# A two-layer MoE and attention kernel: opening of the first routing reordered, four experts' weights no longer stored in split form, three stores moved to another queue

## The chip, the cores and the metric

The kernel runs on one core of one Trainium2 chip. The metric is device time in microseconds (us) of one execution. Engines are named as in the profile: PE (TensorE), DVE (VectorE), ACT (ScalarE), POOL (GpSimd), SP (SyncE). SP, ACT and POOL also issue DMA transfers, each on a queue of its own: SP on q1, ACT on q10, POOL on q0.

## The reference

`x` is 8 x 256 x 256 (2048 tokens of 256 values). The program computes

```
x = x + 0.5 * ffn(layernorm(x))
x = x + attention(layernorm(x))        # 16 heads of 16
x = x + 0.5 * ffn(layernorm(x))        # the same weights again
ffn(t_in): t = rmsnorm(t_in) * norm_w
           logits = t @ gate_w.T + gate_b;  top 4 of 16 experts, softmax over the 4
           h = t @ w1[e].T + b1[e];  a = min(h[0::2], 7);  b = clip(h[1::2], -7, 7)
           y = (a * sigmoid(1.702 a) * (b + 1)) @ w2[e].T + b2[e]
           t_in + sum over the 4 of gate * y
```

Each token goes to 4 of 16 experts, 8192 rows in all. With these inputs the first layer's experts have 5 5 5 5 5 4 5 4 5 4 4 5 4 4 6 5 tiles of 128 rows (75), numbered from 0 in the order of the experts; expert 4 starts at tile 20, expert 8 at 38, expert 11 at 51.

## The kernel before

**Weights in two halves.** A weight in float32 is used as two float32r parts, high and low. `w_raw[e]` in DRAM holds the 128 x 1536 weights of expert e (768 KB: 1024 columns of w1, 512 of w2). Splitting one expert (class `Split`, lines 324 to 386) is three ACT instructions that write the high parts (`high`, line 362), then three DVE instructions that write the low parts (`low`, lines 370 and 372). `store` (line 377) sends both halves (1536 KB) to `w_split[e]` in DRAM. Experts 0 to 3 are split in place in the ring `w` of four buffers, from which the experts are computed; experts 4 to 15 pass through three stage buffers, buffer (e - 4) mod 3. `load` (line 353) of an expert into a stage buffer waits until the store of the expert three before it has landed. After this, every use loads from `w_split`, both in the first layer (experts 4 to 15) and in the second (0 to 15).

**First routing** (`route`, from line 389; 0 to about 120 us). Tokens go in 8 groups of 256. Per group: ACT writes the normalised rows (`rows_made`), PE turns them, ACT copies (`turned`), PE computes logits; DVE does `choice` (top 4), `orders`, `weights` (needs ACT's `ex`, the exponentials), `slots`; POOL then issues 8 indirect DMAs (line 586) that scatter the rows to their experts' regions in DRAM. DVE's order is written out by hand: choice, orders, weights, slots, then the low parts of one expert, `add_biases` of the group before, and the low parts of the second expert if the group has two (`SHARE` = 2 2 2 1 2 1 1 1 experts for the 8 groups, taken from `ORDER`). ACT's is: ex, the high part of the first expert, `turned` of the next group, the high part of the second expert, residual, gates, `rows_made` two groups ahead. SP's queue carries loads and stores of weights in a fixed order; a waiting instruction on it holds all behind it.

In the opening, DVE's first instruction adds 1 to half of the first-layer biases `b_raw` (line 235), and ACT waits for it before its own first activation; then come the statistics of group 0, those of the other 7 groups, their inverse roots on POOL (line 577), and the shifts (`norm_shift`, line 480). Only then does DVE do `choice(0)`.

**Experts** (`experts`, from line 700; about 124 to 350 us and 645 to 855 us). 80 tiles are computed in pairs. DVE's instruction `hb` (line 939) is the first after a tile's hidden matmuls, so its start marks the tile's progress. `y` (line 908) is the second matmul, three pairs later. SP feeds the ring in a strict sequence: `next_first(e)` waits until all tiles of expert e-4 have passed `hb`, issues two 512 KB transfers of w1's halves and a 256 KB broadcast of the bias (lines 737, 732), and waits for their landing (line 748); then `next_second(e-3)` does the same for w2's halves (lines 743, 753). In the first layer SP also issues, before this sequence, the stores of experts 0 to 3; ACT and DVE split experts 12 to 15 inside the loop (`IN_LOOP`), and ACT issues the stores of 12, 13, 14 and 15 at steps 1, 3, 5 and 7 and the load of 15 at step 3.

**Second layer's routing** is part of `attention` (from line 1100). When the scores are done, SP loads both halves of experts 0 to 3 from `w_split` (`early_loads`). At the end, DVE writes the tile table, and goes on to `routed_biases` of the last three groups (line 1762). These alternate with PE and ACT on one bank: PE turns the gates of a group (line 1497) once DVE has added the biases of the group before, ACT copies (`routed_gates`, line 1955), PE multiplies (line 1506), DVE adds. After its last `routed_gates` ACT loads the table for Sigmoid (line 2020), and then fetches the rows `tb` of the first tiles (line 990) once all scattered rows have landed.

## Time and profile before

| what | value |
|---|---|
| median of 3 runs | 880.05 us (879.92, 880.05, 1363.88) |
| the profiled execution | 885.99 us, of which the profile's span is 884.3 us |
| busy | PE 683.8 (77%), DVE 608.2 (69%), POOL 462.3 (52%), ACT 422.9 (48%) |
| moved by DMA | 198.54 MB, mean 225 GB/s |

Three stages share the span: first routing and experts (0 to about 355 us), attention with the second routing (about 365 to 642), second experts and the combination (642 to 884). PE is busy nearly all the time in both expert loops and little in both routings. The shares of the whole span therefore say little about an edit in one stage; the views below are cut by stage. A view of stretches gives start:end, length, the busy us of PE, PEld (weight loads), DVE, ACT and POOL, the granted TensorE clock, the busy share of the 16 DMA engines and GB/s. A timeline gives start and length in us, engine, line, operation, written <- read, and in brackets the idle time before it with what ended it; SPq and ACTq are DMA issues. `hb` rows of a timeline are counted from the first, which is tile 0.

### The profile page before, as it was taken

How to read it: one execution, taken by the hardware profiler on the slowest of the kernel's cores; microseconds unless marked ns; L12 is line 12 of the kernel's file. 1: busy time of each engine (PE TensorE's matmuls, PEld its weight loads, DVE VectorE, ACT ScalarE, POOL GpSimd, SP SyncE). 2: the span in 40 equal slices, each digit the busy share in tenths (PEclk: the TensorE clock that was granted, in tenths of full speed). 3: DMA queues.
4: the chain of work that ended last, by engine and by line, in shares of the span. 5: the costliest groups of instructions: out<-in, count | busy, mean ns of one | idle time of the engine just before them, and what ended most of it. 6: DMA issues, size and time to landing. Idle time of an engine off the chain costs nothing.

```text
span 884.3 us, 17212 instructions
## 1 busy us (share of the span) xinstructions
PE 683.8 (77%) x4630; PEld 543.5 (61%) x4630; DVE 608.2 (69%) x1465; ACT 422.9 (48%) x903; POOL 462.3 (52%) x450
## 2 busy tenths in 40 slices
PE   1536437899999999158898898987279999999990
PEld 1324225678888788046676676655158888788870
DVE  3859716777777777335778877776557777677767
ACT  1646214555555555223666666654125555555550
POOL 3657752556665666442234534334716666656671
PEclk9999998999999999656999999988579999999995
DMA  7699988977887761444344323318846777877765
GB/s 307 249 404 347 363 299 334 333 274 230 273 271 250 234 207 54 150 171 143 143 144 157 137 103 131 121 48 311 297 153 198 232 247 259 256 250 226 249 214 211
DMA packets 88569, 198.54 MB, mean 225 GB/s; under 512 B 13136, under 2 KB 37984, under 8 KB 86432
## 3 DMA queue, kind: packets, MB, share of 16 engines
q1 hardware_dynamic: 48160, 124.29, 39.9%
q0 software_dynamic: 13872, 40.01, 12.2%
q10 hardware_dynamic: 26448, 33.14, 12.0%
q8 instruction: 45, 0.74, 0.3%
q14 instruction: 44, 0.36, 0.1%
HBM read 108.61 MB, written 72.01 MB: 204 GB/s over the span
## 4 chain that ended last, share of the span: by engine, by line
PE 28%; DVE 15%; DMA 7%; issue 4%; POOL 2%; SPq 1%; ACT 1%; DVEq 0%; ACTq 0%
PE s_psT L886 8%; DVE s_a_nm L1619 4%; DMA s_e_own_bias<-b_first 4%; PE s_psG L908 4%; PE s_psG L1339 3%; PE s_psS L1367 2%; DMA s_e_own_w<-w_split 2%; POOL rows L1282 2%; PE s_psO L1402 2%; DVE all_x L2064 2%; PE s_psS L853 1%; PE s_psG L1352 1%; PE s_psS L867 1%; PE s_psT L1383 1%; PE s_psT L1387 1%
## 5 line engine op out<-in xcount | busy, mean ns | idle before, releaser
L1052 POOL DMA_INDIRECT kbuf<-f_e_ys,f_e_place x80 | 83.6, 1045 | 75.6 <-ACT f_e_ys L999 68.6
L886 PE MATMUL f_bank<-f_e_w,f_e_th 128*128 x320 | 118.7, 470 | 3.9 <-issue 3.0
L1052 POOL DMA_INDIRECT kbuf<-s_e_own_ys,s_e_own_place x80 | 81.8, 1023 | 73.4 <-ACT s_e_own_ys L999 66.1
L886 PE MATMUL s_psT<-s_e_own_w,s_e_own_th 128*128 x320 | 116.6, 465 | 1.8 <-ACT s_e_own_th L1024 0.9
L1619 DVE TENSOR_REDUCE s_a_nm<-s_psS 128x4 f32<-128x1024 f32 x64 | 78.3, 1223 | 45.6 <-PE s_psS L1367 45.4
L1282 POOL DMA_INDIRECT rows<-s_a_row,s_a_slot_i x64 | 62.3, 974 | 86.5 <-DVE s_a_slot_i L1747 69.8
L939 DVE TENSOR_TENSOR s_e_own_hb<-s_psT,s_e_own_bias 128x512 f32<-128x512 f32 x80 | 55.3, 691 | 49.9 <-PE s_psT L886 49.8
L939 DVE TENSOR_TENSOR f_e_hb<-f_bank,f_e_bias 128x512 f32<-128x512 f32 x80 | 55.1, 689 | 44.8 <-PE f_bank L886 44.5
L586 POOL DMA_INDIRECT rows<-f_r_row,f_r_slot_i x64 | 63.2, 987 | 31.0 <-issue 18.9
L886 PEld LDWEIGHTS f_bank<-f_e_w,f_e_th 128*128 128x128 f32 x320 | 62.5, 195 | 25.6 <-issue 6.8
L1884 ACT ACTIVATE s_a_pT<-s_psT 128x1024 f32<-128x1024 f32 x62 | 63.3, 1021 | 27.6 <-PE s_psT L1387 27.4
L886 PEld LDWEIGHTS s_psT<-s_e_own_w,s_e_own_th 128*128 128x128 f32 x320 | 61.8, 193 | 22.9 <-issue 3.6
L1058 POOL TENSOR_TENSOR f_e_bc<-f_e_bc,f_e_am 128x512 f32<-128x512 f32 x40 | 53.7, 1342 | 22.9 <-DVE f_e_bc L970 21.9
L1058 POOL TENSOR_TENSOR s_e_own_bc<-s_e_own_bc,s_e_own_am 128x512 f32<-128x512 f32 x40 | 51.9, 1298 | 20.3 <-DVE s_e_own_bc L970 19.4
L853 PE MATMUL f_bank<-all_ident,f_e_tb 128*128 128x128 f32 x160 | 44.7, 283 | 19.5 <-DMA f_e_tb<-rows 19.5
L886 PE MATMUL f_bank<-f_e_w,f_e_tl 128*128 x160 | 58.1, 445 | 0.0
L886 PE MATMUL s_psT<-s_e_own_w,s_e_own_tl 128*128 x160 | 57.2, 439 | 0.0
L908 PE MATMUL f_bank<-f_e_w,f_e_ah 128*128 x320 | 51.8, 284 | 2.4 <-SPq L753 2.3
L908 PE MATMUL s_psG<-s_e_own_w,s_e_own_ah 128*128 x320 | 51.9, 284 | 2.1 <-SPq L753 2.1
L908 PEld LDWEIGHTS f_bank<-f_e_w,f_e_ah 128*128 128x128 f32 x320 | 46.6, 189 | 6.3 <-issue 3.0
L908 PEld LDWEIGHTS s_psG<-s_e_own_w,s_e_own_ah 128*128 128x128 f32 x320 | 46.4, 188 | 6.1 <-issue 2.7
L867 PE MATMUL f_bank<-all_ident,f_e_ac 128*128 128x128 f32 x160 | 43.1, 276 | 7.5 <-DVE f_e_al L947 7.5
(332 smaller groups left out, 1784.7 us busy)
## 6 DMA issues: line engine op xcount, KB each, us to landing
s_e_own_w<-w_split SPq DMA_DIRECT2D x32, 512.0 KB, 4.6
w_split<-stage SPq DMA_DIRECT2D x8, 1536.0 KB, 10.8
f_e_w<-w_split SPq DMA_DIRECT2D x24, 512.0 KB, 5.2
f_e_tb<-rows ACTq DMA_DIRECT2D x80, 144.0 KB, 3.0
s_e_tb<-rows ACTq DMA_DIRECT2D x80, 144.0 KB, 3.0
stage<-w_raw SPq DMA_DIRECT2D x11, 768.0 KB, 11.3
s_a_part<-kbuf SPq DMA_DIRECT2D x8, 1024.0 KB, 5.7
s_a_qs<-s_a_qk SPq DMA_DIRECT2D x32, 256.0 KB, 2.6
```

The lines of the kernel that those rows point to most:

```text
L586: pool.indirect_dma_start(out=rows[:, :], out_offset=bass.IndirectOffsetOnAxis(ap=slot_i[i][:, t, k:k + 1], axis=0), in_=row[i][:, t, :], ...
L853: last = pe.transpose(psT[:, j, k * P:(k + 1) * P], tb[:, (2 * p + j) % (2 * RING), k * P:(k + 1) * P], c["ident"][:, :])
L867: last = pe.transpose(psA[:, j, k * P:(k + 1) * P], ac[:, p % 2, j, k * P:(k + 1) * P], c["ident"][:, :])
L886: last = pe.matmul(psH[j][:, :], left[:, p % 2, j, k * P:(k + 1) * P], w[:, bass.ds(buf, 1), h, k * I2:(k + 1) * I2], start=n == 0, stop=n ...
L908: last = pe.matmul(psY[j][:, 0:D], left[:, p % 2, j, k * P:(k + 1) * P], w[:, bass.ds(buf, 1), h, o:o + D], start=n == 0, stop=n == len(pa ...
L939: dve.tensor_tensor(hb[:, j, :], psH[j][:, :], bias[:, bass.ds(buf, 1), :].rearrange("p a n -> p (a n)"), ALU.add).then_inc(s_hb, 1)
L1052: pool.indirect_dma_start(out=kbuf[:, :], out_offset=bass.IndirectOffsetOnAxis(ap=place[:, n:n + 1], axis=0), in_=ys[:, n, :], in_offset=N ...
L1058: pool.tensor_tensor(bc[:, b, :, :], bc[:, b, :, :], am[:, b, :, :], ALU.mult).then_inc(s_u, 1)
L1282: pool.indirect_dma_start(out=rows[:, :], out_offset=bass.IndirectOffsetOnAxis(ap=slot_i[i][:, t, k:k + 1], axis=0), in_=row[i][:, t, :], ...
L1339: last = pe.matmul(psG[0][:, o * S:(o + 1) * S], wp[:, wh, k, k0 + o * P:k0 + (o + 1) * P], xp[:, xh, k, :], start=k == 0 and (wh, xh) == ...
L1619: dve.tensor_reduce(nm[:, b % 2, :, :, j].rearrange("p t o -> p o t"), src, X_AXIS, ALU.max, negate=True).then_inc(s_mx, 1)
L1884: act.activation(to, score_bank(n)[:, :], ACT.Exp).then_inc(s_e, 1)
```

## The change

- `first_biases` is taken apart: its load is issued by ACT at the same place, but DVE's addition comes after the statistics of all groups, and ACT's store of the result after the high parts of the second expert.
- ACT runs one Exp on a constant before its first real activation. DVE does `choice(0)` before `norm_shift` of groups 1 to 7.
- The order of the splits is 4 5 6 7 8 0 9 10 1 11 2 3 12 ..., and ACT makes the high parts of a group's experts at the end of the previous group's turn, those of experts 4 and 5 in the opening.
- SP loads all of 4 5 6 0 1 2 3 first; from then on it issues store(e) and then load(e+3), which goes into the same stage buffer.
- Experts 0 to 3 are not stored. In the second layer SP loads their raw weights (768 KB instead of 1536 KB each) and the biases, and ACT and DVE split them again: ACT 0 before and 1 to 3 after its pad rows, before the last two `routed_gates`; DVE all four after the tile table, before the last three `routed_biases`.
- The stores of 13, 14 and 15 go from ACT's queue (steps 3, 5, 7) to SP's queue, ahead of the loads of experts 8, 11 and 14. The store of 12 and the load of 15 stay on ACT.

```diff
 class Split:
-    ORDER = (4, 5, 6, 0, 7, 8, 1, 9, 10, 2, 11, 3, 12, 13, 14, 15)
+    FIRST = (4, 5, 6, 7, 8, 0, 9, 10, 1, 11, 2, 3, 12, 13, 14, 15)
+    SECOND = (0, 1, 2, 3)
...
 # route, sync
-        for e in (4, 5, 6, 0, 1):
+        for e in (4, 5, 6, 0, 1, 2, 3):
             split.load(sp, e)
+        split.store(sp, 4)
+        split.load(sp, 7)
+        split.store(sp, 5)
+        split.load(sp, 8)
         sp.wait_ge(s_bias, 16)
         first_biases(sp)
-        split.store(sp, 4)
-        split.load(sp, 2)
-        split.store(sp, 5)
-        split.load(sp, 7)
-        split.load(sp, 3)
         for e in range(6, 12):
             split.store(sp, e)
-            split.load(sp, e + 2)
-        split.load(sp, 14)
+            split.load(sp, e + 3)
...
 # route, vector
         norm_stats(range(GPT, TT))
+        dve.wait_ge(s_raw, 16)
+        dve.tensor_scalar(raw[:, I1:I2], raw[:, I1:I2], 1.0, None, ALU.add).then_inc(s_one_more, 1)
         all_there(dve)
...
-        norm_shift(range(GPT, TT), 2)
         for g in range(NG):
             choice(g)
+            if g == 0:
+                norm_shift(range(GPT, TT), 2)
...
 # route, scalar
+        act.dma_start(raw[:, :], b_raw[:, 0:I2]).then_inc(s_raw, 16)
+        all_there(act, False)
+        act.activation(junk_s[:, :], c["zero"][:, 0:1], ACT.Exp)
         rows_made(0)
+        split.high(act, in_cycle[0][0])
         turned(0)
+        split.high(act, in_cycle[0][1])
+        act.wait_ge(s_one_more, 1)
+        act.dma_start(b_first, raw[:, :]).then_inc(s_bias, 16)
         rows_made(1)
         for g in range(NG):
             act.wait_ge(s_diff, g + 1)
             act.activation(ex[:, :, :], diff[:, :, :], ACT.Exp).then_inc(s_ex, 1)
-            for e in in_cycle[g][:1]:
-                split.high(act, e)
             if g + 1 < NG:
                 turned(g + 1)
-            for e in in_cycle[g][1:]:
-                split.high(act, e)
             residual(g)
             gates(g)
             if g + 2 < NG:
                 rows_made(g + 2)
+            if g + 1 < NG:
+                for e in in_cycle[g + 1]:
+                    split.high(act, e)
...
 # experts, sync
     def early_loads(sp):
         for e in range(NBUF):
-            load_first(sp, e)
-            load_second(sp, e)
+            split.load(sp, e)
+        first_biases(sp)
...
-            sp.wait_ge(s_tb[0], 32)
-            for e in range(NBUF):
-                split.store(sp, e)
...
-    STORES = {1: 12, 3: 13, 5: 14}
+    STORES_SP = {8: 13, 11: 14, 14: 15}
...
         for e in range(NBUF, NE):
+            if first_layer and e in STORES_SP:
+                split.store(sp, STORES_SP[e])
             next_first(e)
...
 # experts, scalar
-            if split is not None and s == 7:
-                split.store(act, 15)
...
-                if s in STORES:
-                    split.store(act, STORES[s])
-                if s == 3:
-                    split.load(act, 15)
+            if first_layer and s == 1:
+                split.store(act, 12)
+            if first_layer and s == 3:
+                split.load(act, 15)
...
 # attention, vector, behind the tile table
+        for e in range(4):
+            again.low(dve, e)
         for g in (b - 2, b - 1, b):
             routed_biases(g)
...
 # attention, scalar
+        again.high(act, 0)
         act.wait_ge(routed.s_ends, 1)
         pad_rows(act, m.phase, table, rows, c, routed.s_pad, FIRST, some=range(NE // 2, NE))
+        for e in range(1, 4):
+            again.high(act, e)
         routed_gates(b - 1)
         routed_gates(b)
```

## Rows read from the trace of the kernel before

**Rows 1.** Busy us (x instructions) by stretch, then clock, DMA share, GB/s
```profile
31.00:62.00 31.00, 10.71 (x46) 7.16 (x44) 19.67 (x68) 12.30 (x25) 22.37 (x23) 1.00 1.01 395
125.00:150.00 25.00, 18.09 (x67) 12.76 (x65) 14.80 (x26) 9.07 (x15) 5.58 (x5) 0.92 1.02 404
```

**Rows 2.** Timeline of POOL, first routing: start us, us, what, idle before
```profile
29.10 1.27 POOL L586 DMA_INDIRECT rows<-f_r_row,f_r_slot_i  x1 [5.06 <-DVE f_r_slot_i L534]
...
67.12 1.21 POOL L586 DMA_INDIRECT rows<-f_r_row,f_r_slot_i  x1 [7.04 <-DVE f_r_slot_i L534]
...
117.26 0.96 POOL L586 DMA_INDIRECT rows<-f_r_row,f_r_slot_i  x1 [0.30 <-issue]
```

**Rows 3.** Waits of POOL to 125 us: us in total, times, longest
```profile
POOL rows L586 <- issue: 18.9, 62, 0.3
```

**Rows 4.** Timelines of DVE and POOL, opening of the first routing
```profile
9.45 0.28 DVE L235 TENSOR_SCALAR f_b_raw<-f_b_raw 16x256 f32<-16x256 f32 x1 [9.45 <-DMA f_b_raw<-b_raw]
...
18.53 4.79 POOL L577 TENSOR_TENSOR f_r_root<-f_r_var,all_minus_half 128x28 f32<-128x28 f32 x1 [6.45 <-DVE f_r_var L474]
...
26.36 0.15 DVE L517 TENSOR_REDUCE f_r_den<-f_r_ex 128x2 f32<-128x8 f32 x1
...
28.63 0.17 DVE L534 CAST f_r_slot_i<-f_r_slot_k 128x8 int32<-128x8 f32 x1
```

**Rows 5.** Timelines of SP's queue and ACT, weights in the first routing
```profile
30.75 0.32 SPq L377 DMA_DIRECT2D w_split<-stage  x1
...
36.87 0.33 SPq L353 DMA_DIRECT2D stage<-w_raw  x1
...
76.05 1.33 ACT L362 ACTIVATE stage<-stage,all_nw 128x512 fp32r<-128x512 f32 x2 [2.68 <-DMA stage<-w_raw]
```

**Rows 6.** The splits' instructions by tile: ns min/median/max, first and last start
```profile
L362 ACT ACTIVATE stage<-stage,all_nw x24: 704/710/725, 24.8 to 172.3; 128x512 fp32r<-128x512 f32 x24
L370 DVE SCALAR_TENSOR_TENSOR stage<-stage,all_nw x24: 735/746/764, 28.7 to 173.1; 128x512 fp32r<-128x512 f32 x24
L372 DVE TENSOR_TENSOR stage<-stage x12: 677/680/691, 30.0 to 175.7; 128x512 fp32r<-128x512 f32 x12
```

**Rows 7.** Timelines, first expert loop: stores, hb of tiles 0, 19, 79, a stall
```profile
124.13 3.34 SPq L377 DMA_DIRECT2D w_split<-f_e_w  x4
...
130.33 0.69 DVE L939 TENSOR_TENSOR f_e_hb<-f_bank,f_e_bias 128x512 f32<-128x512 f32 x1 [3.61 <-PE f_bank L886]
...
139.76 0.47 PE L853 MATMUL f_bank<-all_ident,f_e_tb 128*128 128x128 f32 x1 [3.39 <-DMA f_e_tb<-rows]
...
191.66 0.68 DVE L939 TENSOR_TENSOR f_e_hb<-f_bank,f_e_bias 128x512 f32<-128x512 f32 x1
...
347.06 0.69 DVE L939 TENSOR_TENSOR f_e_hb<-f_bank,f_e_bias 128x512 f32<-128x512 f32 x1 [0.23 <-PE f_bank L886]
```

**Rows 8.** Timeline of SP's queue, first loads of experts 7 and 15
```profile
192.50 0.79 SPq L737 DMA_DIRECT2D f_e_w<-w_split  x2
...
291.49 0.79 SPq L737 DMA_DIRECT2D f_e_w<-w_split  x2
```

**Rows 9.** Waits of PE from 125 to 370 us
```profile
PE f_bank L908 <- SPq L753: 2.3, 2, 1.7
```

**Rows 10.** Timelines of ACT and DVE, end of the second routing
```profile
624.27 7.33 ACTq L319 DMA_DIRECT2D rows<-all_pad  x8
...
631.95 0.68 DVE L1762 TENSOR_TENSOR all_x<-s_psR,all_x 128x512 f32<-128x512 f32 x1
...
639.08 0.20 ACT L2020 ACTIVATE s_a_junk_s<-all_zero 128x1 f32<-128x1 f32 x1
...
641.80 2.91 ACTq L990 DMA_DIRECT2D s_e_tb<-rows  x6
```

**Rows 11.** Timeline of DVE, second layer's hb of tiles 0 and 19
```profile
650.79 0.69 DVE L939 TENSOR_TENSOR s_e_own_hb<-s_psT,s_e_own_bias 128x512 f32<-128x512 f32 x1 [3.59 <-PE s_psT L886]
...
695.00 0.68 DVE L939 TENSOR_TENSOR s_e_own_hb<-s_psT,s_e_own_bias 128x512 f32<-128x512 f32 x1
```

More of the change, by code:

```diff
@@ L385, in stored, with route @@
         n, nth = self.turn(e)
-        queue.wait_ge(self.s_out[n], 16 * nth)
-def route(program, nc, m, c, there, x, table, rows, banks, routed, split, s_bias, first_biases):
+        queue.wait_ge(self.s_out[n - self.DIRECT], 16 * nth)
+def route(program, nc, m, c, there, x, table, rows, banks, routed, split, b_raw, b_first, first_biases):
     s_x_in, loaded, made, all_there, make_pick = there
@@ L428, in route @@
     SHARE = (2, 2, 2, 1, 2, 1, 1, 1)
-    done = 0
-    in_cycle = []
+    in_cycle, at = [], 0
     for n in SHARE:
-        in_cycle.append(Split.ORDER[done:done + n])
-        done += n
+        in_cycle.append(split.order[at:at + n])
+        at += n
     def since(engine, sem, value):
@@ L694, in _, with experts @@
             last.then_inc(s_b, 1)
-def experts(program, m, own, c, table, rows, kbuf, w_split, b_first, banks, routed, s_add, split=None):
+def experts(program, m, own, c, table, rows, kbuf, w_split, b_first, banks, routed, s_add, split, first_layer):
     NBUF, NY, RING, BANK, AHEADP = 4, 8, 8, 8, 4
@@ L726, in experts @@
     HID = KC * I2
[L727 to L729 removed]
+    split.ring = w
     def load_bias(sp, e, b):
@@ L926, in low_parts @@
         def low_parts(s, at):
-            if split is not None:
+            if first_layer:
                 for e, k in IN_LOOP.get((s, at), ()):
@@ L1000, in high_parts @@
         def high_parts(s, at):
-            if split is not None:
+            if first_layer:
                 for e, k in IN_LOOP.get((s, at), ()):
@@ L1185, in attention @@
     s_scat, s_nmr = routed.s_scat, m.sem("nmr")
-    early_loads, early_ready = early
+    early_loads, again = early
     s_vz = m.sem("vz")
@@ L2080, in second @@
         m_e = m.stage("e")
-        free, _, early = experts(behind, m_e, m_e.aside(shared), c, table, rows, kbuf[1], w_split, b_first, banks, routed, s_add)
+        again = Split(m.stage("w"), c, [], w_raw, w_split, Split.SECOND)
+        free, _, early_loads = experts(behind, m_e, m_e.aside(shared), c, table, rows, kbuf[1], w_split, b_first, banks, routed, s_add, again, False)
         W = GPT * D
@@ L2096, in ffn @@
     routed, behind = Routed(m, ROWS1, True), Program()
-    split = Split(m.stage("w"), c, proj.stage, w_raw, w_split)
+    split = Split(m.stage("w"), c, proj.stage, w_raw, w_split, Split.FIRST)
     m_e = m.stage("e")
-    _, first_biases, _ = experts(behind, m_e, m_e, c, table, rows, kbuf, w_split, b_first, banks, routed, s_add, split)
-    route(program, nc, m.stage("r"), c, there, x, table, rows, banks, routed, split, s_bias, first_biases)
+    _, first_biases, _ = experts(behind, m_e, m_e, c, table, rows, kbuf, w_split, b_first, banks, routed, s_add, split, True)
+    route(program, nc, m.stage("r"), c, there, x, table, rows, banks, routed, split, b_raw, b_first, first_biases)
     program.then(behind)
@@ L2121, in build @@
             proj = Projections(nc, mem, m, w_qkv, w_oT)
-            s_bias = first_biases(program, m.stage("b"), b_raw, b_first)
-            ffn(program, nc, m, c, there, x, table, rows, kbuf[0], w_raw, w_split, b_first, s_bias, proj)
+            ffn(program, nc, m, c, there, x, table, rows, kbuf[0], w_raw, b_raw, w_split, b_first, proj)
             program.run(nc)
@@ L2126, in build @@
             program, m = Program(), Memory(nc, phase, "s")
-            second(program, nc, m, c, x, table, rows, kbuf, proj, w_split, b_first, out)
+            second(program, nc, m, c, x, table, rows, kbuf, proj, w_raw, w_split, b_first, out)
             program.run(nc)
```

73 lines of the change are left out of this document (25 added, 48 removed).

## The prediction

> **What bounds the kernel now.** I read the stages first, then the one engine that sets the end of each. In the first routing the DMA engines are full [rows 1], but the end is POOL's: 64 scatters from 29.10 to 118.22 us [rows 2]. One takes 0.96 us and is followed by a 0.3 us issue gap [rows 3], so a group of 8 lasts 10.1 us and all 64 last 80.9. The rest is starvation: 7.04 us ahead of group 3 [rows 2]. In the first expert loop the stall to see is PE waiting 3.39 us for rows `tb` [rows 7], in a stretch where DMA is full and PE is busy 18.1 of 25 us [rows 1]; SP's four stores of experts 0 to 3 had been issued just before [rows 7]. The bad start is visible in `hb`: tile 19 comes 61.3 us after tile 0 in the first layer [rows 7], 44.2 us after it in the second, which stores and splits nothing [rows 11]. Later the loop is near a second limit, SP's serial sequence of loads: from expert 7's load to expert 15's it takes 99.0 us [rows 8], PE's own pace is about the same, and PE already waits for it 2.3 us in two places [rows 9]. At the end of the second routing ACT is free at 639.28 and fetches the first rows at 641.80 [rows 10]: some 2 us of slack, no more.
>
> **Part 1, the opening.** DVE no longer starts at 9.45 [rows 4] behind the bias load. The statistics can then run only as x lands, so I take 0.8 us off the start of the long root on POOL at 18.53 [rows 4] (ends: 0, if x's arrival sets it already, and 2). `choice(0)` now runs under that 4.79 us root, and DVE goes from the shift straight to orders. What then comes last is ACT's `ex` behind `rows_made(1)`; from the first step of weights to the slots is 2.44 us [rows 4]. With root end 22.5, shift 0.3, rows 1.1 and ex 0.2, first slots are at 26.7 and the first scatter at 27.0 instead of 29.10: 2.1 us earlier. The high parts of experts 4 and 5 lie under the root.
>
> **Part 2, the splits one group up.** The high parts of group 1's experts, 6 and 7, now stand ahead of `ex(1)` on ACT, and 7 shares a buffer with 4. So `ex(1)` waits for: low parts of 4 (2 x 0.75 + 0.68, overlapping to 1.95 [rows 6]) until 28.7, store of 4, load of 7, high parts of 7. A store into an empty queue took 6.1 us (30.75 to 36.87 [rows 5]); for a load of half the size on its own I take 4.3 (ends: 3, half a store; 6.1, a whole one). Expert 7 lands at 39.1, high parts end at 41.1, `ex` and slots 2.7 later, scatter at 44.2, where POOL would be free at 37.1. It starves 7.1 us, as before, only two groups earlier. From there SP repeats: load(e+3) and store(e+1) together, and wait. Between 30.75 and 76.05 the queue carried five stores and six loads, 12.6 MB in 45.3 us [rows 5], so 2.8 us for a load; with the store's 6.1 to 6.4 a period is 9.1 us, below POOL's 10.1. But the four biases (1 MB, 3.8 us by the same rate) now stand once in this chain, and groups 2 and 4 have two experts to make. Stepping through, groups 2, 3 and 4 wait another 0.9 us each. The last scatter ends at 27.0 + 80.9 + 7.1 + 2.7, that is 117.7 less the 0.3 behind the last: 117.4 instead of 118.2. The first routing gains 0.8 us, between -4 and +5 by the bounds of the load and of the period.
>
> **Part 3, four stores less.** 6.3 MB leave the stretch from 124 to about 145 us. I take it that the loop then starts like the second layer's, 44.2 us to tile 19, plus 4.5 for the twelve split parts that DVE and ACT still have inside it (half of 12 x 0.75 [rows 6]; ends: 0 and 9). ACT is also rid of three stores, each of which made it wait for DVE. Tile 19 comes 48.7 after tile 0 instead of 61.3, with part 2 13.4 us earlier. That is not yet the end of the stage.
>
> **Part 4, stores of 13 to 15 on SP's queue.** SP's sequence starts with tile 19 [rows 7, 8] and then runs 99.0 us to expert 15's load without much waiting for tiles; starting it 13.4 us earlier moves it 13.4. But each store stands ahead of a load whose landing SP waits for. I price it 3, 4.2 and 4.2 us: the 1.5 MB need 5 to 5.7 us at the rate of rows 5, less what overlaps with the load's fixed part. 11.4 us in all; ends: 0, if loads pass the store as they did while it was on another queue, and 3 x 6.1 = 18. Expert 15's load is thus issued at 291.49 - 13.4 + 11.4 = 289.5, and the tail behind it is unchanged: the first layer ends 2.0 us earlier, and PE waits for SP some 12 us in place of 2.3 [rows 9].
>
> The Trainium skill (DMA: Bandwidth & Descriptors, Queues, rings and completion order) says that each DMA engine takes turns between the queues that have work, and takes descriptors of one queue in order. This speaks against the move: on ACT's queue a store shares the engines with the loads, on SP's it is in front of them. By it the full 11 us stand; without it the sum would be that of the first rival. The row nearest to it here, the 45.3 us of rows 5, agrees.
>
> **Part 5, splitting again in the second layer.** SP's early loads shrink from 7.3 to 4.2 MB, which nothing waits for. High parts of 0 lie in ACT's wait for the counts; 1 to 3 follow the pad rows, which end at 631.6 [rows 10], and are done by 637.4. DVE's twelve low parts, 4 x 1.97 = 7.9 us, start at 632.0 in place of the biases at 631.95 [rows 10]. Behind these DVE instructions queue the three `routed_biases`; PE's gates, ACT's `routed_gates` and ACT's table load wait for them in turn. That chain took from 631.95 to 639.28 [rows 10], and is shifted whole: ACT is free at 647.2, issues the first fetch at 647.8 instead of 641.80. Cost 6.0 us; the ends are 5 and 8, a gain is excluded since ACT cannot fetch before its last `routed_gates`. Fewer bytes elsewhere in attention: none, attention's loads are unchanged.
>
> **Sum.** -2.0 (parts 1 to 4) + 6.0 (part 5) = +4.0 us on the profiled execution: 885.99 becomes 890. That execution is 0.7% above the median of the runs, so I scale: 880.05 becomes 884.
>
> **Rivals.** *The stores cost SP nothing* (they overlap with its waits for tiles; for it: DMA is busy only 0.8 of the time in the later loop and PE's wait was just 2.3 us; against: rows 5 and 8). Then parts 3 and 4 give -13.4, with +6 a total of -7.4: 872.7, and 868 if the loop starts as cleanly as the second layer's. Chance 0.22. *Store and load on one buffer in turn set the first routing* (its place: SP's queue, groups 2 to 5): it decides as soon as a period is above POOL's 10.1 us; at 11.7 (load and store both near their upper end, 6.1 and 6.1) five periods lose 8, and stores priced nearer 6.1 in the loop lose another 4: +16, 896. Slower than before. Chance 0.2. *The change does not do what it says*: the late tiles at 125 to 150 us come from the cold start and the in-loop splits, not from the four stores; then tile 19 gains only some 4 us, and the sum is -4.6 + 7 (stores, partly in the slack gained) + 6: 889. Chance 0.1. My own case has 0.48.
>
> **Numbers.** About 2%, 17.6 us, is what a measurement of this kernel can tell from no change. The first rival reaches below 862 only if the second layer's wait is hidden as well (0.05); above 897.7 both bounds of the second rival are needed (0.07). The rest, 0.88, is within 2%. The range takes the first rival's 869 and the second's 896, with a little above: 869 to 897. My own case alone spans 878 to 890.
>
> **What would show it.** First scatter near 27.0; POOL starved once for about 7 us ahead of group 1; last scatter near 117.4. No `tb` stall of PE at 139, tile 19's `hb` near 178. PE waits for SP's second loads (line 753) around experts 8 to 11, ten us or more in total. At the end of the second routing DVE's biases start near 640 less the shift, and the first fetch comes about 6 us late against the rest of that layer. What would make me wrong: loads that pass the stores on SP's queue, a store-load period above 10.1 us, or ACT reaching the fetch on time.

## The result and the profile after

The changed kernel took 900.41 us (median of 4 runs, 893.91 to 901.08) against 880.72 in the runs beside it (four, of which one took 1363.88 us and is no part of the ratio): ratio 1.021, 95% interval 1.0151 to 1.027. The profiled execution took 901.08 us (span 899.4), 15.1 more than the profiled one of before, which with 885.99 us lay 5.3 above its median. DMA moved 189.10 MB instead of 198.54: fewer bytes, more time.

Marks of progress, in us from the start of the span (last scatter: start of POOL's 64th; `hb` by tile; the stage's last is tile 79):

| | last scatter | hb 0 | hb 19 | hb 79 | second layer hb 0 | its last |
|---|---|---|---|---|---|---|
| before | 117.3 | 130.3 | 191.7 | 347.1 | 650.8 | 852.8 |
| after | 121.8 | 138.2 | 192.6 | 360.0 | 666.2 | 867.8 |
| difference | +4.5 | +7.9 | +0.9 | +12.9 | +15.4 | +15.0 |

Of the pair's 15 us all but 2.5 are there when the first layer ends. POOL's scatters after (timeline, against [rows 2]):

```profile
26.71 1.27 POOL L572 DMA_INDIRECT rows<-f_r_row,f_r_slot_i  x1 [3.64 <-DVE f_r_slot_i L516]
...
43.89 1.21 POOL L572 DMA_INDIRECT rows<-f_r_row,f_r_slot_i  x1 [7.05 <-DVE f_r_slot_i L516]
...
55.03 1.21 POOL L572 DMA_INDIRECT rows<-f_r_row,f_r_slot_i  x1 [1.00 <-DVE f_r_slot_i L516]
...
69.28 1.21 POOL L572 DMA_INDIRECT rows<-f_r_row,f_r_slot_i  x1 [4.19 <-DVE f_r_slot_i L516]
...
81.47 1.21 POOL L572 DMA_INDIRECT rows<-f_r_row,f_r_slot_i  x1 [2.12 <-DVE f_r_slot_i L516]
```

The first scatter is 2.4 us earlier than before and the pause ahead of group 1 is the one predicted. But the pauses go on: 14.4 us in these four, where before there was one of 7.04. What DVE waits for is `ex`, and `ex` of a group now stands on ACT behind the high parts of that same group's experts (timeline of ACT; 39.19 is expert 7, 48.58 expert 8, 64.57 expert 9):

```profile
39.19 1.33 ACT L345 ACTIVATE stage<-stage,all_nw 128x512 fp32r<-128x512 f32 x2 [8.04 <-DMA stage<-w_raw]
40.43 0.61 ACT L345 ACTIVATE stage<-stage 128x512 fp32r<-128x512 f32 x1
40.95 0.19 ACT L623 ACTIVATE f_r_ex<-f_r_diff 128x8 f32<-128x8 f32 x1
...
48.58 1.33 ACT L345 ACTIVATE stage<-stage,all_nw 128x512 fp32r<-128x512 f32 x2 [3.20 <-DMA stage<-w_raw]
...
64.57 1.33 ACT L345 ACTIVATE stage<-stage,all_nw 128x512 fp32r<-128x512 f32 x2 [8.05 <-DMA stage<-w_raw]
```

The weights arrive late because SP's queue alternates store(e) and load(e+3), where the load waits for that store to land (timeline of SP; L360 is a store, L336 a load, L722 the four biases, L301 the pad rows):

```profile
44.12 0.33 SPq L336 DMA_DIRECT2D stage<-w_raw  x1
44.49 2.45 SPq L722 DMA_DIRECT2D f_e_bias<-b_first  x4
46.99 0.43 SPq L360 DMA_DIRECT2D w_split<-stage  x1
58.80 0.33 SPq L336 DMA_DIRECT2D stage<-w_raw  x1
...
69.24 0.33 SPq L336 DMA_DIRECT2D stage<-w_raw  x1
69.61 0.43 SPq L360 DMA_DIRECT2D w_split<-stage  x1
79.64 0.33 SPq L336 DMA_DIRECT2D stage<-w_raw  x1
...
91.26 0.33 SPq L336 DMA_DIRECT2D stage<-w_raw  x1
...
102.88 0.33 SPq L336 DMA_DIRECT2D stage<-w_raw  x1
...
114.77 0.33 SPq L336 DMA_DIRECT2D stage<-w_raw  x1
116.91 7.45 SPq L301 DMA_DIRECT2D rows<-all_pad  x8
```

A period is 10.4 to 11.9 us, above POOL's 10.1, and the one that holds the biases is 14.7 (44.12 to 58.80): the longest of the later pauses, 4.19 us ahead of group 3, is the wait for expert 9, whose load ends that period. And the eight pad rows stand behind the last load: they go out from 116.91, before the change from 103.43. The first fetch, which needs them landed, starts 6.3 us after the last scatter's end instead of 3.0 (timelines of SP and ACT, first before, then after):

```profile
103.43 6.17 SPq L319 DMA_DIRECT2D rows<-all_pad  x8
121.20 2.92 ACTq L990 DMA_DIRECT2D f_e_tb<-rows  x6
```

```profile
129.10 2.92 ACTq L971 DMA_DIRECT2D f_e_tb<-rows  x6
```

In the loop the four stores are gone, the stall of [rows 7] with them, and SP's sequence now carries three other stores (timeline of SP; L727 is w1's load, L733 w2's, L360 the store):

```profile
201.29 0.80 SPq L733 DMA_DIRECT2D f_e_w<-w_split  x2
205.00 0.32 SPq L360 DMA_DIRECT2D w_split<-stage  x1
206.59 1.62 SPq L727 DMA_DIRECT2D f_e_w<-w_split  x2
...
219.57 0.80 SPq L733 DMA_DIRECT2D f_e_w<-w_split  x2
223.75 0.80 SPq L727 DMA_DIRECT2D f_e_w<-w_split  x2
...
230.70 0.80 SPq L733 DMA_DIRECT2D f_e_w<-w_split  x2
...
302.10 0.80 SPq L727 DMA_DIRECT2D f_e_w<-w_split  x2
```

Between the load of w1 behind a store and the next step lie 13.0 us (206.59 to 219.57), without a store in front 7.0 (223.75 to 230.70). From expert 7's load (193.34) to expert 15's the sequence takes 108.8 us, against 99.0 in [rows 8]. PE's waits for SP, against [rows 9]:

```profile
PE f_bank L889 <- SPq L743: 8.6, 3, 6.1
```

At the end of the second routing DVE's low parts run from 643.22 to 650.93, the three biases behind them, and ACT's table load and fetch come last (timeline of ACT, against [rows 10]):

```profile
652.38 0.37 ACT L1933 ACTIVATE s_a_gT<-s_psR 16x256 f32<-16x256 f32 x1 [4.18 <-PE s_psR L1473]
656.37 0.37 ACT L1933 ACTIVATE s_a_gT<-s_psR 16x256 f32<-16x256 f32 x1 [3.62 <-PE s_psR L1473]
656.76 1.28 ACT L2001 ACT_TABLE_LOAD   x1
657.24 0.89 ACTq L971 DMA_DIRECT2D s_e_tb<-rows  x2
```

DVE's tile table is 11.3 us later than before, the fetch 15.4: this routing costs 4.2 us more.

### The profile page after: what moved, and what is told of

Read it like the earlier page. It is cut to its first block, busy times and chain, and to the rows that moved or that the text cites. A ratio compares the mean times of both kernels' runs of the same rounds, so it can differ in the third digit from the quotient of the medians.

```text
span 899.4 us, 17221 instructions
## 1 busy us (share of the span) xinstructions
PE 686.2 (76%) x4630; PEld 542.9 (60%) x4630; DVE 616.5 (69%) x1477; ACT 429.1 (48%) x916; POOL 465.9 (52%) x450
## 2 busy tenths in 40 slices
DMA packets 86265, 189.10 MB, mean 210 GB/s; under 512 B 12880, under 2 KB 37728, under 8 KB 84640
## 4 chain that ended last, share of the span: by engine, by line
PE 25%; DVE 17%; DMA 9%; issue 3%; SPq 1%; ACT 1%; POOL 0%; DVEq 0%; ACTq 0%
PE s_psT L867 7%; DMA s_e_own_bias<-b_first 5%; DVE s_a_nm L1595 5%; PE s_psG L889 3%; DMA s_e_own_w<-w_split 3%; PE s_psG L1315 3%; PE s_psS L1343 2%; PE s_psO L1378 2%; DVE all_x L2045 2%; PE s_psG L1328 1%; PE s_psS L834 1%; PE s_psS L848 1%; PE s_psR L1482 1%; SPq L727 1%; PE s_psT L1359 1%
## 5 line engine op out<-in xcount | busy, mean ns | idle before, releaser
L1258 POOL DMA_INDIRECT rows<-s_a_row,s_a_slot_i x64 | 64.7, 1011 | 85.9 <-DVE s_a_slot_i L1723 69.3
L867 PEld LDWEIGHTS f_bank<-f_e_w,f_e_th 128*128 128x128 f32 x320 | 62.3, 195 | 24.5 <-issue 6.1
L980 ACT ACTIVATE f_e_ys<-f_bank,f_e_tb 128x256 f32<-128x256 f32 x80 | 38.0, 474 | 26.9 <-PE f_bank L889 26.7
```

The lines of the kernel that those rows point to most:

```text
L867: last = pe.matmul(psH[j][:, :], left[:, p % 2, j, k * P:(k + 1) * P], w[:, bass.ds(buf, 1), h, k * I2:(k + 1) * I2], start=n == 0, stop=n ...
L980: act.activation(ys[:, n, :], psY[j][:, 0:D], ACT.Copy, scale=tb[:, slot, bass.ds(e + D, 1)]).then_inc(s_ys, 1)
L1258: pool.indirect_dma_start(out=rows[:, :], out_offset=bass.IndirectOffsetOnAxis(ap=slot_i[i][:, t, k:k + 1], axis=0), in_=row[i][:, t, :], ...
```

## The experiments

All kernels but the two compared above carry one more edit, a guard: a few maxima (with 0, 1 or 16) on registers that are loaded from the table of tiles. The rows with a + are the kernel before, guarded, with that part of the change; the rows below *changed, guarded* are that kernel with the edit named. Ratios are to the kernel before, unguarded, run on the same chip beside them; they are not the ratio of the two medians and can differ from it by about 0.4%. Brackets hold 95% intervals. Different groups of runs used different chips, so ratios compare more safely across rows than medians do. The marks come from one profile each.

| run | median us | ratio | last scatter | hb 0 | hb 19 | hb 79 |
|---|---|---|---|---|---|---|
| before, guarded | 880.01 | 1.000 [0.9972, 1.0028] | 116.6 | 129.4 | 191.7 | 345.5 |
| + new first routing | 889.95 | 1.0135 [1.008, 1.019] | 121.4 | 137.5 | 198.9 | 352.7 |
| + stores on SP | 890.76 | 1.0106 [1.0052, 1.016] | 117.1 | 130.6 | 190.1 | 358.0 |
| + second split only | 878.41 | 0.9967 [0.9937, 0.9997] | 116.4 | 128.9 | 185.9 | 339.3 |
| changed, guarded | 903.32 | 1.0248 [1.0183, 1.0314] | 121.6 | 137.7 | 192.3 | 360.1 |
| stores on ACT again | 887.24 | 1.0074 [1.0038, 1.011] | 120.8 | 137.7 | 196.4 | 350.2 |
| old first routing | 891.28 | 1.0112 [1.0049, 1.0175] | 116.8 | 129.5 | 184.0 | 351.9 |
| SP lag, early biases | 901.89 | 1.0266 [1.0201, 1.033] | 128.9 | 141.3 | 194.6 | 361.2 |
| SP lag, late biases | 895.00 | 1.014 [1.009, 1.0191] | 121.3 | 133.6 | 186.9 | 353.8 |
| ACT order of before | 896.24 | 1.0214 [1.0152, 1.0276] | 117.6 | 135.4 | 189.7 | 352.8 |
| the last two together | 887.42 | 1.0069 [1.0046, 1.0092] | 113.8 | 126.2 | 179.5 | 346.3 |
| and stores on ACT | 875.15 | 0.994 [0.9913, 0.9967] | 113.1 | 126.8 | 182.9 | 336.5 |
| biases first | 897.46 | 1.017 [1.0123, 1.0216] | 120.8 | 136.8 | 191.6 | 361.8 |
| second split only, biases first | 876.92 | 0.9964 [0.9934, 0.9994] | 116.6 | 129.1 | 186.8 | 340.7 |
| second split only, new opening | 880.38 | 0.9993 [0.9969, 1.0017] | 119.3 | 132.2 | 188.7 | 340.8 |

**Control.** The changed kernel with the guard alone, and the kernel before with it:

```diff
-            self.engine.load(self.regs[first:first + BANK], table[...])
+            self.engine.load(self.raw or regs, table[...])
+            for raw, reg in zip(self.raw, regs):
+                self.engine.reg_alu(reg, raw, 0, ALU.max)
```

> The changed kernel with one maximum added per register that is loaded from the tile table and waited against (80 on PE, a few on SP). It is the base of the variants that follow. If these register operations cost nothing on the path: 900 us, as the changed kernel, first hb near 138, tile 19 near 192.6, tile 79 near 358. If PE's queue feels them: up to 2 us per layer more, 904.

> The kernel before with the guard alone (maxima on the registers that come from the table), the control for the next two. Theory: the guard costs 0 to 2 us, 880 to 883. Rival (the guard itself is what the runs on the changed kernel measured): 885 or more.

903.32 and 880.01 us. The first is near the 904 of its rival, but its interval (1.0183 to 1.0314) overlaps that of the changed kernel without the guard, and its marks in the first layer agree with it within 0.5 us; on the kernel before the ratio is 1.000. The guard costs nothing that can be seen, so the runs below can be read as edits of the two kernels.

**Which part costs.** First each of two parts taken out of the changed kernel, then each put alone into the kernel before, and the third part alone.

```diff
-    STORES_SP = {8: 13, 11: 14, 14: 15}
+    STORES_ACT = {1: 12, 3: 13, 5: 14}
...
+            if first_layer and s == 7:
+                split.store(act, 15)
```

> Base a0 with the stores of 13, 14 and 15 back on ACT's queue at steps 3, 5 and 7. Theory 'the stores on SP's queue stand ahead of loads for which SP waits': first(8), first(11) and first(14) take 7.5 us again instead of 13, from tile 19 to tile 79 the hb take 155 us as before instead of 165.6, PE's wait for second loads falls from 8.6 to 2 us; ACT waits for DVE again (1 to 2 us by tile 19). Total 892. Rival 'SP's chain is late only because the loop starts late, a store costs the same on any queue': 900, with the 10 us lost elsewhere.

The old first routing: opening, order of the experts, SP's queue and ACT's cycles as before (the main lines).

```diff
-    FIRST = (4, 5, 6, 7, 8, 0, 9, 10, 1, 11, 2, 3, 12, 13, 14, 15)
+    FIRST = (4, 5, 6, 0, 7, 8, 1, 9, 10, 2, 11, 3, 12, 13, 14, 15)
...
-        for e in (4, 5, 6, 0, 1, 2, 3):
+        for e in (4, 5, 6, 0, 1):
...
-                split.load(sp, e + 3)
+                split.load(sp, e + 2)
```

> Base a0 with the whole first routing in the old order (opening, position of the splits, order of SP's queue); still without the stores of experts 0 to 3, with the second split in the second layer and with the stores 13 to 15 on SP. Theory 'the new order of the routing costs what the first hb says': first hb near 130, tile 19 near 184, tile 79 near 350, total 892. Rival 'PE waits for SP anyway later, so a late start is absorbed': 899 with a longer wait of PE for SP's second loads.

The second split alone is both of these edits together on the changed kernel:

> The changed kernel with the first routing in the order of before and the stores of experts 13 to 15 back on ACT's queue: of the change only one part is left, experts 0 to 3 not stored in the first layer and split again in the second. My theory (each part has its own price: new first routing +8 to +12, stores on SP +10 to +16, four stores less -7, second split +4): tile 19 of the first layer some 54 us after tile 0 (before 61.3), PE waits for SP under 3 us, first layer about 7 us shorter, second routing 4 us longer: 877 to 880, ratio 0.995 to 0.999 to the kernel before. Rival (the second split or the cold code of the new order costs more than the four stores save): 886 to 890. Rival (the two undone parts overlap, so undoing both gives no more than undoing one): 887 to 891.

Into the kernel before, the new first routing (the last diff the other way round, with the opening) and, in the other run, the stores on SP's queue (the main lines):

```diff
-            if split is not None and s == 7:
-                split.store(act, 15)
...
+            if split is not None and e in STORES_SP:
+                split.store(sp, STORES_SP[e])
             next_first(e)
```

> The kernel before with the guard and only the first of the three parts of the change: the new opening, the splits one group up and SP's new order in the first routing; experts 0 to 3 are still stored in the loop, and the stores of 13 to 15 stay on ACT's queue. Theory (the new first routing has a price of its own): last scatter starts at 121 to 122 instead of 117.3, first hb at 137 to 138 instead of 130.3, total 8 to 12 us over the control: 889 to 893. Rival (the loop gives it back, since its start is bound by DMA and the stores of 0 to 3): tile 19 comes no later than in the control, 881 to 884.

> The kernel before with the guard and only the stores of 13 to 15 moved from ACT's queue to SP's. Theory (each store stands in front of a load whose landing SP waits for, and the load behind it takes 12.5 to 13 us instead of 7.5): PE waits for SP 6 to 9 us instead of 2.3, total 10 to 14 us over the control: 891 to 896. Rival (without the other two parts SP has slack at the loop's start): 0 to 5 us, 881 to 886.

The parts have prices of their own, and they add: +1.35% and +1.06% alone, -0.33% for the second split, in sum +2.1%, where the whole change has +2.1 [1.5, 2.7] and, guarded, +2.5 [1.8, 3.1]. Taken out of the changed kernel the two save 12.0 us (first routing) and 16.1 us (stores on SP) by the medians; the other pairs of the stores give 890.76 - 880.01 = 10.8, 891.28 - 878.41 = 12.9, and 887.42 - 875.15 = 12.3 (below). By the ratios the four are 15.3, 9.3, 12.8 and 11.4 us, and the intervals (up to 0.7% on either side for the runs of four) allow one price for all. No run of this group came out on the side of its rival.

The table shows where the stores on SP cost. From tile 19 to tile 79 every kernel with them needs 163 to 170 us, every one without them 152 to 155.4 (before guarded 153.8, stores on ACT again 153.8, second split only 153.4). Waits of PE for SP, and transfers of w1 and w2 from issue to landing in that stretch (the view by tile, 200 to 300 us; min, median, max), first in the kernel before with the stores on SP:

```profile
PE f_bank L920 <- SPq L753: 8.2, 3, 5.2
DMA to landing us min/median/max: 2.6/3.6/8.9
```

in the changed kernel:

```profile
DMA to landing us min/median/max: 2.8/3.8/9.7
```

and in the changed kernel with the stores back on ACT's queue, where they are over by then:

```profile
PE f_bank L896 <- SPq L743: 0.4, 1, 0.4
DMA to landing us min/median/max: 3.0/4.1/5.6
```

Median landings are no longer, only those behind a store are (9.7 us against a longest of 5.6 with no store under way). On ACT's queue the same stores go out between 157.1 and 179.4 us, ahead of tile 19; the loads beside them land after 7.8 us at most (the same view, 135 to 185 us), and the cost is that tile 0 to tile 19 takes 56.1 to 58.8 us instead of 53.3 to 54.8 (kernels without the four stores). That is the whole trade: pair by pair 2.5 to 4.2 us early against 13.3 to 14.5 late (153.8 against 167.8 in this one). One thing is not separated: the stores changed their queue and also went out 48 to 105 us later. No run has them on ACT's queue at the late time, or on SP's queue behind the load instead of ahead of it.

**What in the first routing costs.** I first took the alternation on SP's queue alone for the cause. Every store from expert 6 on is then followed by the load of a buffer that came free one cycle earlier; the biases right behind the first store:

```diff
-        split.load(sp, 7)
+        sp.wait_ge(s_bias, 16)
+        first_biases(sp)
         split.store(sp, 5)
-        split.load(sp, 8)
-        sp.wait_ge(s_bias, 16)
-        first_biases(sp)
+        split.load(sp, 7)
         for e in range(6, 12):
             split.store(sp, e)
-            split.load(sp, e + 3)
+            split.load(sp, e + 2)
+        split.load(sp, 14)
```

> Base a0; only SP's order in the first routing is changed: store(e) is followed by load(e+2) (as in the kernel before), so that a load's wait for its buffer is over when SP comes to it, and the biases stand right behind store(4). Theory 'SP holds the next store back while it waits for the one before, which makes the store-load period 10.4 to 11.9 us, and holds back the pad rows until 117': the period falls to about 9, the last scatter ends near 119, SP's pad rows start before 110, first hb near 131 to 133, total 894. Rival 'the DMA engines are full, order is nothing': period and first hb stay within 1 us, 900.

A miss: 901.89 us. The last periods did fall to 8.6 to 9.5 us (stores at 70.00, 79.45, 88.08 and 97.53), but expert 7, which group 1's `ex` waits for, now came behind the biases and a store, POOL starved 14.2 us at once, and the last scatter was 7 us later. Then with load 7 first again and the biases behind store 10:

```diff
-            split.load(sp, e + 3)
+            split.load(sp, e + 2)
+        sp.wait_ge(s_bias, 16)
+        first_biases(sp)
```

> The changed kernel, but on SP's queue in the first routing every store from expert 6 on is followed by the load two places on (whose buffer came free a cycle ago) instead of the load that needs the store just issued, and the four biases stand behind store 10 instead of in front of store 6. Theory (the first routing is set by store and load on one buffer in turn on SP's queue): SP's period falls from 10.4 to 11.9 us below POOL's 10.1, the last scatter starts 4 to 6 us earlier (116 to 118 instead of 121.8), the first layer ends 6 to 9 us earlier: 894 to 897 against 903 with the same guard. Rival (ACT's order, high parts of the next group ahead of its ex, sets it, whatever SP does): last scatter at 121 or later, 901 to 904.

The total is as the theory had it, 895.00, but not for its reason: the last scatter stays at 121.3 us, as the rival said. POOL's pauses are 14.2 us in all, for 14.4 in the changed kernel, though the later periods are 8.6 to 9.5 us: they now lie ahead of groups 1 and 2, the second behind expert 8, whose load stands behind the store of 6. What moved are the pad rows (timeline of SP) and with them the fetch (timeline of ACT), 2.4 us behind the last scatter's end instead of 6.3 (the place of the biases and the lag of the loads were changed together and are not separated):

```profile
103.69 4.82 SPq L301 DMA_DIRECT2D rows<-all_pad  x8
```

```profile
124.64 2.92 ACTq L982 DMA_DIRECT2D f_e_tb<-rows  x6
```

So the other half had to lie on ACT. High parts again behind their own group's `ex`, all else as changed:

```diff
+            for e in in_cycle[g][:1] if g else ():
+                split.high(act, e)
             if g + 1 < NG:
                 turned(g + 1)
...
-            if g + 1 < NG:
-                for e in in_cycle[g + 1]:
-                    split.high(act, e)
```

> The changed kernel with the guard, and on ACT's queue in the first routing the high parts of a group's experts stand behind that group's ex again (as before), not ahead of it; the opening and SP's order are the changed ones. Theory (SP's store and load on one buffer in turn, and the pad rows behind its last load, set the end): the starvation moves from group 1 to later groups, SP's periods stay above 10.1 us, first hb 136 to 138, total 899 to 903. Rival (ACT's order sets it, as SP's lag alone did not move the last scatter): last scatter near 117, first hb near 132, total 893 to 897.

The rival was right on the last scatter: 117.6, with 9.8 us of pauses for 14.4, though SP's periods and its pad rows (116.03) are as in the changed kernel. The fetch comes 7.8 us behind the last scatter, so of the 4 us only 2.3 reach the first `hb`, which at 135.4 is nearer the theory's 136 to 138 than the rival's 132. The total, 896.24, says little: its ratio 1.0214 lies within the interval of 1.0248.

```profile
117.60 0.96 POOL L572 DMA_INDIRECT rows<-f_r_row,f_r_slot_i  x1 [0.30 <-issue]
```

```profile
126.36 2.92 ACTq L981 DMA_DIRECT2D f_e_tb<-rows  x6
```

Both edits together:

> The changed kernel with the guard and both earlier edits of the first routing together: high parts behind their own group's ex on ACT, and the lagging loads, late biases and earlier pad rows on SP. Theory (two mechanisms that add: ACT's order makes the last scatter 4 us late, SP's last load makes the pad rows and with them the first fetch 4 us late): last scatter starts at 116 to 118, first hb comes at 129 to 131, PE still waits for SP some 8 us, total 890 to 893. Rival (one mechanism seen twice): first hb 133 or later, 894 to 897. A third reading: with both, SP's lag lets other experts come late, last scatter 119 or later.

Two mechanisms, and more than their sum: hb 0 comes 4.1 us earlier with one, 2.3 with the other, 11.5 with both (126.2 instead of 137.7). The last scatter goes from 121.6 to 121.3 with SP's order alone, to 117.6 with ACT's, to 113.8 with both. While one is in place it covers part of the other. The total, 887.42, is below what either reading had. POOL's pauses are down to 6.0 us, the first fetch is at 117.17, 2.4 us behind the last scatter's end:

```profile
113.80 0.96 POOL L574 DMA_INDIRECT rows<-f_r_row,f_r_slot_i  x1 [0.30 <-issue]
```

```profile
117.17 2.92 ACTq L983 DMA_DIRECT2D f_e_tb<-rows  x6
```

The opening by itself: the kernel with the second split only, and in it the changed opening (experts' order, SP's order but for the biases, which stand one place later, and ACT's cycles of before; stores on ACT). Against that kernel this edit, which brought the old opening back, is left out:

```diff
+        norm_shift(range(GPT, TT), 2)
         for g in range(NG):
             choice(g)
-            if g == 0:
-                norm_shift(range(GPT, TT), 2)
```

> A candidate, with the guard: the changed opening (choice of group 0 ahead of the norm shift, high parts of 4 and 5 under the root) and the second split, with the experts' order, SP's order (biases one place later) and ACT's cycles of before, and the stores of 13 to 15 on ACT. Theory (the opening alone is worth what it saves at the first scatter, as far as SP's chain to group 3 starts earlier too): first scatter at 26.5 to 27, last scatter 115 to 116.5, 0 to 2 us better than the run with the second split alone: 876 to 878, ratio 0.994 to 0.997. Rival (the starvation ahead of group 3 grows by what the opening saves): 878 to 880.

880.38 us, ratio 0.9993 [0.9969, 1.0017], where the second split only has 0.9967 [0.9937, 0.9997]: no gain, rather a small loss. The first scatter starts at 27.09, but POOL starves ahead of group 3 for 11.0 us instead of 7.0 and the last scatter is at 119.3: the rival, and slightly more. The 2 us of the opening are swallowed by the next wait for weights; the biases, which now delay the store of expert 5 (34.51 us), have a share in it that was not separated.

**The second layer.** Biases first, low parts between them, in the changed kernel and in the one with the second split only:

```diff
-        for e in range(4):
-            again.low(dve, e)
-        for g in (b - 2, b - 1, b):
-            routed_biases(g)
+        for n, g in enumerate((b - 2, b - 1, b)):
+            routed_biases(g)
+            again.low(dve, n)
+        again.low(dve, 3)
```

> The changed kernel, and in the second layer DVE makes the three routed biases first, with one expert's low parts behind each. Theory: the time from the last scatter of the second routing to the first fetch falls by 4 us, second layer's first hb at 662 instead of 666 against the rest, total 899 where the changed kernel with the same guard has 903. Rival (the fetch then waits for the landing of the rows): 2 us or less, 901 to 903.

> As the run with the second split alone, and in the second layer DVE makes the three routed biases first, with one expert's low parts behind each, instead of all twelve low parts ahead of them. Theory: ACT's chain of gates, table load and first fetch no longer waits for the low parts, the second layer starts 4 us earlier: 873 to 876. Rival (the fetch then waits for something else, the landing of the rows or the table, and the low parts reach SP's ready signals late): only 0 to 2 us, 877 to 880.

897.46 us against 903.32 (ratios 1.017 and 1.0248), but 876.92 against 878.41 (0.9964 and 0.9967): the totals show nothing certain. The traces show a small gain. From DVE's last step on the tile table to the first `hb` of the second layer it takes 18.9 to 19.0 us in the four kernels that store experts 0 to 3, 23.0 to 23.2 in the eleven with the second split, and 20.3 and 20.6 with the biases first. So the second split costs 4.1 us here, and the biases first give 2.5 to 2.7 of them back, of which tile 19 keeps 1.6 to 1.8. The last step on the table, in the changed kernel:

```profile
643.13 0.18 DVE L1819 TENSOR_SCALAR all_table<-s_a_real_n 128x32 int32<-128x32 f32 x1
```

and, with the first fetch, in the changed kernel with the biases first:

```profile
648.85 0.18 DVE L1828 TENSOR_SCALAR all_table<-s_a_real_n 128x32 int32<-128x32 f32 x1
659.20 0.36 ACTq L980 DMA_DIRECT2D s_e_tb<-rows  x1
```

The fetch comes 10.4 us behind the table instead of 14.1 and 3.3 us behind the start of POOL's last scatter, as in the kernels without the second split (9.9 and 3.3); with the low parts first it was 5.1 behind the scatter. Why no more could be had: ACT makes its own high parts behind the pad rows, they end at 654.0, and only then does it turn to the gates (timeline of ACT):

```profile
653.41 0.61 ACT L345 ACTIVATE s_e_own_w<-s_e_own_w 128x512 fp32r<-128x512 f32 x1
653.93 0.36 ACT L1942 ACTIVATE s_a_gT<-s_psR 16x256 f32<-16x256 f32 x1
657.90 0.37 ACT L1942 ACTIVATE s_a_gT<-s_psR 16x256 f32<-16x256 f32 x1 [3.62 <-PE s_psR L1482]
```

The loop's start (44.2 us to tile 19) then takes 45.1. From hb 79 to the second layer's hb 0, the whole of attention included, the 13 profiles with the second split have a mean of 306.8 us (304.6 to 309.4), the four without it 303.6 (301.3 to 306.7): 3.2 us, with a spread as wide as that; the 4.1 us from the table on are the better measure. 6 were predicted.

**A version that beats both.** Both orders mended and the stores back on ACT:

> A candidate, with the guard: the changed kernel with both orders of the first routing mended (high parts behind their own group's ex, lagging loads, late biases) and the stores of 13 to 15 back on ACT's queue. Theory (the price of the stores on SP's queue is the same whatever the routing): last scatter near 114, first hb near 126, PE waits for SP under 2 us, 10 us below the run with both orders alone: 875 to 879, ratio 0.992 to 0.997, the fastest of all. Rival (the loop's start is set by the landing of w_split loads, so that an earlier first hb is given back): tile 19 no earlier than 185, ratio 0.997 to 1.0.

875.15 us, ratio 0.994 [0.9913, 0.9967]. The price of the stores held with this routing too (12.3 us). That is 0.6% under the kernel before, clear of the noise. The margin over the kernel with the second split only (0.9967) is within the two intervals.

## Why the prediction was wrong

It said 884 in a range of 869 to 897; 900.41 was measured. In the profiled pair it said +4.0 for +15.1. The 0.2 rival at 896, store and load on one buffer in turn, was the nearest; its condition, a period above 10.1 us, came true, but mending the period alone left the last scatter where it was; it was worth 3.8 us there (117.6 to 113.8) only once ACT's order was mended too. Against the marks forecast, part 2 missed by 8.7 us, part 3 by 5.7, part 4 by 0.5, part 5 and attention by -3.5 and the second loop by -0.4: the 11 us of the pair. The other 5 us of the miss in the medians are the profiled execution of before, from which the forecast was scaled down.

- **Part 1** held: root at 17.56 for 17.7, first scatter at 26.71 for 27.0. That it is worth anything did not: with the opening 0.9993, without it 0.9967.
- **Part 2** failed, and with 8.7 us at hb 0 (138.2 for 129.5) it is the largest part of the error. It failed in three places. The period was taken as 9.1 us from the mean rate of [rows 5], where loads and stores overlapped; in strict alternation it is 10.4 to 11.9, with POOL's 10.1 between. ACT's high parts ahead of `ex` were priced for group 1 and with 0.9 us each for groups 2 to 4, 2.7 in all; measured were 1.0, 4.2 and 2.1, in all 7.3, and moving them back gives 4.0 us at the last scatter (121.6 to 117.6). And SP's pad rows stand behind a last load that now waits for the last store: no term of the sum had them, though I had listed SP's queue. They hold the fetch 3.3 us longer, which mending SP's order gives back. Two smaller things: expert 7 came on time by luck, its store 1.0 us faster than priced (28.36 to 33.51) and its load 1.4 slower (5.7 for 4.3). And the sum 29.10 + 80.9 + 7.04 - 0.3 gives 116.7 for the kernel before, where 118.2 was read, since some scatters took 1.0 to 1.4 us for 0.96; so 1.5 us of the gain were none, and by its own terms the part lost 0.7 us where it said it gained 0.8.
- **Part 3** was right in kind (the stall is gone, tile 19 comes closer to tile 0) and too large: 54.4 us for 48.7, before 61.3; the split parts and the rest of the start were put at 4.5 us over the second layer's 44.2 (ends 0 and 9) and are 10.2. Taking the four stores alone (before guarded against second split only) gives 62.3 - 56.9 = 5.4 us, the stores' move off ACT the rest. On this point the third rival (only some 4 us of the gain come from the four stores) was nearer than the part's 12.6. The second layer's 44.2 us is not the start of a loop that also splits four experts; what fills the 10.2 us was not taken apart.
- **Part 4**: the term was right in sum, 9.8 us more in SP's sequence for 11.4, and the waits of PE 8.6 for 12. Single stores were dearer than the 3, 4.2 and 4.2: from a load of w1 behind a store to the next load of w2 it takes 12.5 to 13.0 us, where before the mean of all eight was 7.7; the five without a store got 0.7 us shorter. By tile 79 the price was 12.1 us, since the last tiles add 2.3, and 10 to 16 in the totals. The first rival ("stores cost SP nothing") is refuted. By the page DMA: Bandwidth & Descriptors of the Trainium skill (Queues, rings and completion order) a queue's descriptors are taken in order. This case agrees: a load behind a store landed after up to 9.7 us, loads beside stores on ACT's queue after at most 7.8, and with no store under way after at most 5.6. The forecast went wrong elsewhere.
- **Part 5** was too dear: 4.1 us from the tile table to the first `hb`, for 6.0. The shift of ACT's chain was right, 7.7 us for 7.9. But ACT issues the first fetch 0.48 us after the table load begins, 1.0 before its last activation ends; before, 2.5 us lay between that end and the fetch ([rows 10]), and these 3.5 us of slack took the rest.
- **The sum** had no term of its own in which two small delays on different queues cover each other, so both looked cheap from the trace of before.

What stays open: whether the stores' removal really saved more in the first pair (16.1 us by the medians) than in three others (10.8 to 12.9); the intervals allow that it did not. In the profiles 9.9 of it are in the first layer, like the others; the rest lies in attention and the second loop (200.3 against 196.8 us from hb 0 to the last), where the two kernels are the same, and where profiles of one kernel also differ by such amounts.

## What to carry to other kernels

A work item of low urgency (splitting weights for later) may be moved earlier on a queue only if nothing urgent stands behind its wait: here it stood ahead of `ex`, and the pad rows of the next stage stood behind its last load. When a load has to wait for a store on the same buffer, interleave so that it waits for the store of a cycle ago, and price strict alternation by how long a store takes to land behind the load in front of it (here 10.0 to 11.5 us, where the first one, with nothing in front, took 5.2), not by the mean rate of an overlapped stretch. And a store of 1.5 MB belongs where nobody waits for the transfers behind it: the bytes were the same, place and time together were worth some 10 us. Last, cut a noisy total at marks: 2.5 us that no total here could show repeat to 0.3 us between two fixed instructions.

## What the runs showed of the hardware

The same three stores of 1.5 MB cost the loop 13.3 to 14.5 us in front of the loads on SP's queue and 2.5 to 4.2 us on ACT's, although they moved to a stretch where the DMA engines had room: busy 0.80 there without a store, 0.87 to 0.91 with one (stretches of the changed kernel; columns as in [rows 1]).

```profile
205.00:220.00 15.00, 14.40 (x88) 11.77 (x87) 10.40 (x19) 7.29 (x20) 8.76 (x8) 1.00 0.87 302
247.00:260.00 13.00, 12.56 (x76) 10.05 (x73) 8.77 (x17) 6.90 (x18) 8.09 (x8) 1.00 0.91 340
285.00:298.00 13.00, 10.75 (x67) 8.83 (x65) 9.75 (x18) 6.11 (x16) 8.00 (x7) 1.00 0.89 320
224.00:236.00 12.00, 11.30 (x73) 9.57 (x71) 9.46 (x18) 6.54 (x17) 6.70 (x8) 1.00 0.80 259
```

The clock stayed at 2.4 GHz (granted 1.00) in all four: the loss is waiting, not a slower TensorE.

POOL's indirect scatters take longer while DVE makes low parts. In the changed kernel's second routing four of the last six took 1.36 to 1.63 us (643.44 to 650.21, DVE's low parts from 643.22 to 650.93), where before the change each of the last ten took 0.96 (timelines of POOL, after and before):

```profile
646.37 1.62 POOL L1258 DMA_INDIRECT rows<-s_a_row,s_a_slot_i  x1 [0.30 <-issue]
```

```profile
634.69 0.96 POOL L1282 DMA_INDIRECT rows<-s_a_row,s_a_slot_i  x1 [0.30 <-issue]
```

With the biases first only one took 1.36. The last scatter starts 9.0 us behind the tile table with the low parts first, 6.6 without the second split and 7.0 with the biases first. The runs show that the two coincide; they do not show why.
